# Projecting by tiles of 128 rows, a third bank for the sums at the end, and layer norm in three groups

## The chip, the cores and the metric

One Trainium2 chip, all 8 cores, the same program on each with its own half of one batch entry (512 rows). The metric is the device time in microseconds of the slowest core. Engines: PE is TensorE, PEld its weight loads, DVE is VectorE, ACT is ScalarE, POOL is GpSimd, SP is SyncE, which here only issues DMAs.

## The reference

Two attention layers over the same context (154 rows), cut to what matters:

```python
# layer 0: one head over 256 columns
q = left @ Wq; k = right @ Wk; v = right @ Wv
x = softmax(q @ k.T * 256 ** -0.5) @ v + left
# layer 1: 16 heads of 64, causal mask, output projection, residual, layer norm
Qh, Kh, Vh = heads(x @ W_Q), heads(ctx @ W_K), heads(ctx @ W_V)
attn = softmax(Qh @ Kh.T / sqrt(64) + mask)
out = merge(attn @ Vh) @ W_O
x = x + out
y = (x - mean(x)) * rsqrt(var(x) + 1e-5) * gamma + beta
```

x is (4, 1024, 256), the context (4, 154, 256), all float32.

## The kernel before

Each core has 512 rows, as four tiles (t = 0 to 3) of 128. Layer 0 gives yT, the layer's output with columns on partitions. Layer 1 runs over four groups g of four heads (two pairs p = 2g and 2g + 1) and over the tiles: step s = 4g + t, sixteen in all.

Products of the second layer are made of a high and a low float32r part: a value is copied as `_hi` by ScalarE, and the rest is written as `_lo` by VectorE (for wq and wo by GpSimd), so one product is three matmuls (`product`, line 782). Transposes and the attention times the values are plain float32. The main items of the lists, with what each does:

- `keys g`, `queries p`: projections of context and yT (PE), taken as hi by ScalarE and lo by VectorE. `y m` is the output of layer 0 (two halves m), `y_add m` adds the residual into yT, `y_hi m` and `y_lo m` split it.
- `scores s pair`: scores of two heads in bank scores0 or scores1. `max s pair` on VectorE (with the mask first where t = 0), `exp s pair` on ScalarE, `inverse s` on VectorE, `norm s` on GpSimd (line 355). The next `scores` of that pair needs the exp done.
- `turn s`: transposes of the four heads' probabilities into the bank turned_main, and of the last 26 context rows into turned_tail. `turned_out s` copies turned_main out, by VectorE or ScalarE as the lists say; the next turn needs it. `tail_hi`, `tail_lo` take the tails of a group.
- `attend_tail p`, `attend p` (line 964): probabilities times values for a pair; for the last two pairs they are made in halves of two tiles (`attend_half`, line 996). `attend_hi`, `attend_lo` take the result into cT.
- `keep`: puts yT, transposed back, into the accumulating banks acc0 (tiles 0 and 1) and acc1 (tiles 2 and 3). `project p half` adds pair p's share of the output projection for two tiles. After project 7 of a half, `moments`, `centre`, `deviation` (the root, on ScalarE), `rstd` and `result` make the layer norm of two tiles, and SP sends each tile out.

The table ORDERS (lines 53 to 101) sets the order. It writes out what each of the four engines does in a row; every engine walks its list in order, and waits on semaphores stand inside the functions. A PSUM bank's next user waits until the list's previous user has been read (`free_bank`, from `bank_users`).

Of the kernel before, what the change touches and what calls it, by code (L numbers as in the profile page):

```python
# [7 lines left out]
ACT = mybir.ActivationFunctionType  # L8
# [31 lines left out]

BANKS = ("scores0", "scores1", "acc0", "acc1", "job0", "job1", "turned_main", "turned_tail")
# [18 lines left out]
        attend_tail 0, scores 7 0, attend 0, turn 4, attend_tail 1, scores 7 1, scores 8 0, turn 5,  # L60
        attend 1, scores 8 1, turn 6, scores 9 0, queries 6, scores 9 1, turn 7, project 0 0, scores 10 0,
        project 0 1, scores 10 1, queries 7, turn 8, scores 11 0, project 1 0, project 1 1, scores 11 1,
        turn 9, scores 12 0, attend_tail 2, attend_tail 3, scores 12 1, attend 2, attend 3, scores 13 0,
        turn 10, scores 13 1, project 2 1, turn 11, project 2 0, scores 14 0, project 3 0, scores 14 1,
        attend_tail 4, turn 12, attend_tail 5, attend 4, attend 5, scores 15 0, turn 13, scores 15 1,
        project 4 0, project 3 1, project 5 0, attend_half_tail 6 0, turn 14, attend_half_tail 7 0,
        attend_half 6 0, attend_half 7 0, turn 15, project 6 0, project 7 0, attend_half_tail 6 1,
        attend_half_tail 7 1, attend_half 6 1, attend_half 7 1, project 4 1, project 5 1, project 6 1,
        project 7 1""",
    "scalar": """  # L70
        keys0_out, exp0 0, exp0 1, exp0 2, exp0 3, values0_hi, turn0_hi, keys_hi 0, wq_hi 0, y_hi 0,
        wq_hi 1, y_hi 1, keys_hi 1, keys_hi 2, keys_hi 3, queries_hi 0, wq_hi 2, queries_hi 1, wo_hi 0,
        values_tail_hi, exp 0 0, exp 0 1, values_tail_twice, exp 1 0, exp 1 1, queries_hi 2, values_out 0,
        exp 2 0, exp 2 1, values_out 1, queries_hi 3, exp 3 0, exp 3 1, wq_hi 3, turned_out 1, exp 4 0,
        exp 4 1, queries_hi 4, exp 5 0, exp 5 1, tail_hi 0, exp 6 0, turned_out 3, queries_hi 5, exp 6 1,
        exp 7 0, wo_hi 1, wo_hi 2, exp 7 1, attend_hi 0, exp 8 0, attend_hi 1, exp 8 1, queries_hi 6,
# [15 lines left out]
        max 12 1, attend_lo 2, inverse 11, max 13 0, turned_out 10, inverse 12, max 13 1, attend_lo 3,
        turned_out 11, tail_lo 2, max 14 0, max 14 1, inverse 13, attend_lo 4, max 15 0, turned_out 13,
        inverse 14, attend_lo 5, max 15 1, tail_half_lo 0, inverse 15, attend_half_lo 6 0,
        attend_half_lo 7 0, tail_half_lo 1, moments 0, centre 0, attend_half_lo 6 1, rstd 0,
        attend_half_lo 7 1, result 0, moments 1, centre 1, rstd 1, result 1""",
    "gpsimd": """
        wq_lo 0, wq_lo 1, norm 0, norm 1, wo_lo 0, wq_lo 2, norm 2, wq_lo 3, norm 3, norm 4, norm 5,
# [995 lines left out]
```

## Time and profile before

| what | value |
|---|---|
| time, the two runs | 92.45 and 96.88 us, median 94.67 us |
| profiled execution, its own time | 92.36 us |
| span of its slowest core (core 7) | 90.6 us (all cores 89.2 to 90.6) |
| PE busy | 81.7 us, 90% of the span |
| VectorE busy | 62.1 us, 69% |
| ScalarE busy | 63.4 us, 70% |
| GpSimd busy | 40.3 us, 45% |
| granted TensorE clock, mean of core 7 | 0.987 |

The span runs from a core's first to its last instruction; the time has what lies around it too. Busy shares are over the whole span: an engine with 70% can still hold the others up in a stretch. All times in timelines and chains are microseconds from the start of the span.

### The profile page before, as it was taken

How to read it: one execution, taken by the hardware profiler on the slowest of the kernel's cores; microseconds unless marked ns; L12 is line 12 of the kernel's file. 1: busy time of each engine (PE TensorE's matmuls, PEld its weight loads, DVE VectorE, ACT ScalarE, POOL GpSimd, SP SyncE). 2: the span in 40 equal slices, each digit the busy share in tenths (PEclk: the TensorE clock that was granted, in tenths of full speed). 3: DMA queues.
4: the chain of work that ended last, by engine and by line, in shares of the span. 5: the costliest groups of instructions: out<-in, count | busy, mean ns of one | idle time of the engine just before them, and what ended most of it. 6: DMA issues, size and time to landing. Idle time of an engine off the chain costs nothing.

```text
span 90.6 us, 1656 instructions; the slowest of 8 cores (89.2 to 90.6 us)
## 1 busy us (share of the span) xinstructions
PE 81.7 (90%) x538; PEld 67.0 (74%) x538; DVE 62.1 (69%) x148; ACT 63.4 (70%) x208; POOL 40.3 (45%) x53
## 2 busy tenths in 40 slices
PE   5995998997999999998999999999999999999600
PEld 5974966896788668987765999995699389697500
DVE  1002457799669976968888968978699188279580
ACT  6001457979699999999998789975893967696010
POOL 4999300190000449996047976550294506500000
PEclk9999999999999999999999999999999999999995
DMA  2989999997000000000000000000000000000303
GB/s 47 271 185 292 303 300 376 278 328 275 5 0 4 0 0 0 11 0 0 0 0 0 0 0 7 0 0 0 0 7 0 0 0 0 7 0 0 116 0 116
DMA packets 2744, 6.63 MB, mean 73 GB/s; under 512 B 304, under 2 KB 944, under 8 KB 2736
## 3 DMA queue, kind: packets, MB, share of 16 engines
q1 hardware_dynamic: 2736, 6.54, 23.5%
q8 instruction: 4, 0.07, 0.3%
q14 instruction: 4, 0.03, 0.1%
HBM read 6.01 MB, written 0.52 MB: 72 GB/s over the span
## 4 chain that ended last, share of the span: by engine, by line
PE 89%; DVE 4%; issue 2%; ACT 0%; DVEq 0%
PE scores L782 16%; PE acc L782 15%; PE job L782 12%; PE turned_main L930 8%; PE job L964 6%; PE job L790 6%; PE turned_main L790 4%; PE scores L803 4%; PE turned_tail L790 3%; PE job L996 2%; PE job L941 2%; PE job L943 2%; PE turned_tail L936 2%; PE scores L790 1%; PE acc L790 1%
## 5 line engine op out<-in xcount | busy, mean ns | idle before, releaser
L355 POOL TENSOR_TENSOR probs<-exps,inv_sums 128x512 f32<-128x512 f32 (+1 forms) x32 | 21.7, 702 | 28.8 <-DVE inv_sums L656 28.8
L472 ACT ACTIVATE exps<-scores,neg_max 128x154 f32<-128x154 f32 x64 | 24.2, 389 | 5.4 <-DVE neg_max L650 4.6
L650 DVE TENSOR_REDUCE neg_max<-scores 128x2 f32<-128x308 f32 x32 | 14.9, 474 | 4.4 <-PE scores L782 3.8
L472 ACT ACTIVATION_READ_ACCUMULATOR exps<-scores,neg_max 128x1 f32 x64 | 13.0, 203 | 0.0
L782 PE MATMUL scores<-keys_hi,qT_hi 128*128 128x308 f32 x32 | 11.8, 368 | 0.0
L930 PE MATMUL turned_main<-ident,probs 128*128 128x128 f32 x64 | 9.7, 274 | 0.3 <-DVE pt_main L671 0.3
L782 PE MATMUL scores<-keys_hi,qT_lo 128*128 128x308 f32 x32 | 9.7, 304 | 0.0
L782 PE MATMUL scores<-keys_lo,qT_hi 128*128 128x308 f32 x32 | 9.7, 303 | 0.0
L782 PE MATMUL acc<-wo_hi,cT_hi 128*128 128x256 f32 x32 | 9.3, 291 | 0.0
L930 PEld LDWEIGHTS turned_main<-ident,probs 128*128 128x128 f32 x64 | 7.5, 140 | 2.1 <-POOL probs L355 1.0
L782 PE MATMUL acc<-wo_lo,cT_hi 128*128 128x256 f32 x32 | 8.9, 279 | 0.0
L782 PE MATMUL acc<-wo_hi,cT_lo 128*128 128x256 f32 x32 | 8.9, 279 | 0.0
L570 DVE TENSOR_TENSOR cT_lo<-job,cT_hi 128x512 fp32r<-128x512 f32 (+1 forms) x10 | 5.7, 574 | 4.6 <-ACT cT_hi L384 4.6
L782 PEld LDWEIGHTS scores<-keys_hi,qT_hi 128*128 128x128 f32 x32 | 6.0, 188 | 3.7 <-issue 1.8
L361 POOL TENSOR_TENSOR wq_lo<-wq_raw,wq_hi 128x512 fp32r<-128x512 f32 x4 | 5.1, 1284 | 7.9 <-ACT wq_hi L384 7.9
L671 DVE COPY pt_main<-turned_main 128x512 f32<-128x512 f32 x10 | 6.9, 688 | 0.4 <-PE turned_main L930 0.3
L782 PE MATMUL job<-yT_hi,wq_hi 128*128 128x512 f32 x16 | 6.3, 396 | 0.5 <-issue 0.5
L782 PEld LDWEIGHTS scores<-keys_lo,qT_hi 128*128 128x128 f32 x32 | 6.1, 190 | 0.6 <-issue 0.5
L782 PEld LDWEIGHTS acc<-wo_hi,cT_hi 128*128 128x128 f32 x32 | 6.0, 188 | 0.4 <-issue 0.4
L570 DVE TENSOR_TENSOR qT_lo<-job,qT_hi 128x512 fp32r<-128x512 f32 x8 | 5.5, 683 | 1.3 <-ACT qT_hi L384 1.2
L782 PE MATMUL job<-yT_lo,wq_hi 128*128 128x512 f32 x16 | 6.3, 392 | 0.0
L782 PE MATMUL job<-yT_hi,wq_lo 128*128 128x512 f32 x16 | 6.3, 392 | 0.0
(125 smaller groups left out, 191.3 us busy)
## 6 DMA issues: line engine op xcount, KB each, us to landing
pt_main<-packed_dram SPq DMA_DIRECT2D x4, 512.0 KB, 11.5
wq_raw<-packed_dram SPq DMA_DIRECT2D x2, 512.0 KB, 11.6
wo_raw<-packed_dram SPq DMA_DIRECT2D x2, 512.0 KB, 13.9
x_halves<-packed_dram SPq DMA_DIRECT2D x2, 256.0 KB, 6.7
out_dram<-yT SPq DMA_DIRECT2D x4, 128.0 KB, 2.1
head<-packed_dram SPq DMA_DIRECT2D x1, 416.0 KB, 3.4
wq_s<-packed_dram SPq DMA_DIRECT2D x1, 256.0 KB, 4.0
wv_s<-packed_dram SPq DMA_DIRECT2D x1, 256.0 KB, 8.1
```

The source lines that it names most:

```text
L355: last = pool.tensor_tensor(dst, exps[:, s % RING, :, first:first + width], inv_sums[:, t, :].unsqueeze(2).broadcast_to([P, HG, width]), A ...
L361: return pool.tensor_tensor(dst, whole, hi.bitcast(F32), ALU.subtract)
L472: last = act.activation(exps[:, s % RING, h, :], bank_of("scores", s, pair)[:, a * J:(a + 1) * J], ACT.Exp, bias=neg_max[:, t, h:h + 1], a ...
L570: return dve.tensor_tensor(dst, whole, hi.bitcast(F32), ALU.subtract)
L650: dve.tensor_reduce(neg_max[:, t, 2 * pair:2 * pair + 2], two, AX.X, ALU.max, negate=True)\
L671: dve.tensor_copy(pt_main[:, g % 2, :, t * P:(t + 1) * P], bank_of("turn", s)[:, :].rearrange("p (h n) -> p h n", h=HG)).then_inc(main_out, 1)
L782: last = pe.matmul(dst, a, b, start=start and k == 0 and m == 0, stop=stop and k == n - 1 and m == 2, skip_group_check=not (start and stop))
L790: last = pe.matmul(dst, left(k), right(k), start=k == 0, stop=k == KD - 1, **more)
L803: pe.matmul(bank_of("warm")[:, 0:P], zeros, zeros, start=True, stop=True)
L930: last = pe.transpose(bank_of("turn", s)[:, h * P:(h + 1) * P], probs[:, s % RING, h * JM:(h + 1) * JM], ident[:, :])
L936: pe.transpose(bank_of(*tail)[:, t * P:(t + 1) * P], probs[:, s % RING, HG * JM:], ident[:, :])\
L964: last = pe.matmul(rows[a * DK:(a + 1) * DK, :], v_main[:, (HG * g + h) * DK:(HG * g + h + 1) * DK], pt_main[:, g % 2, h, :], start=False, ...
```

## The change

Three things change, and all four lists of ORDERS with them.

1. `keep` and `project` work on one tile of 128 rows instead of two. `project p half` with two tiles becomes `project p t`.
2. The sums have three places: acc0 for tiles 0 and 1, acc1 for tile 2 alone, and for tile 3 the bank scores1, once the last scores in it have been read. `keep 3` therefore stands late on PE's list, and all eight `project p 3` behind it.
3. The layer norm is made in three groups, tiles 0 and 1, tile 2, tile 3, each as its bank is finished. `result` of the first group also waits until keep 3 has read yT, over which the results are written.

```diff
+ACC_OF = (0, 0, 1, 2)
+NORMS = ((0, 1), (2,), (3,))
...
-        elif kind == "keep":
-            for half in range(2):
-                users[f"acc{half}"].append(("acc", half))
+        elif kind == "keep" and at[0] != 1:
+            users[("acc0", None, "acc1", "scores1")[at[0]]].append(("acc", ACC_OF[at[0]]))
...
-            def moments(half):
-                dve.wait_ge(finished, half + 1)
-                for t in range(2):
-                    dve.bn_stats(stats[:, 2 * half + t, :], sums_of(half)[:, t, :]).then_inc(stats_ready, 1)
...
+            def moments(n):
+                dve.wait_ge(finished[n], len(NORMS[n]))
+                for t in NORMS[n]:
+                    dve.bn_stats(stats[:, t, :], sums_of(t)).then_inc(stats_ready, 1)
...
+            def keep(t):
+
+                if t == 0:
+                    pe.wait_ge(y_out, KD)
+                if t == 3:
+                    free_bank("acc", ACC_OF[t])
+                for m in range(KD):
+                    last = pe.matmul(acc_of(t)[:, m * P:(m + 1) * P], yT[:, m, t * P:(t + 1) * P], ident[:, :],
+                                     is_transpose=True, start=t != 1 and m == 0, stop=False, skip_group_check=True)
+                if t == 3:
+                    last.then_inc(kept, 1)
...
-            def project(p, half):
-
-                pe.wait_ge(c_lo, p + 1 if p < PAIRS - 2 else PAIRS - 2 + 2 * half + p % 2 + 1)
+            def project(p, t):
+
+                pe.wait_ge(c_lo, p + 1 if p < PAIRS - 2 else PAIRS - 2 + 2 * (t // 2) + p % 2 + 1)
                 pe.wait_ge(wo_lo, p // 2 + 1)
-                for t in (2 * half, 2 * half + 1):
-                    done = add_pair(p, t, last=p == PAIRS - 1)
+                done = add_pair(p, t, last=p == PAIRS - 1)
                 if p == PAIRS - 1:
-                    done.then_inc(finished, 1)
+                    done.then_inc(finished[ACC_OF[t]], 1)
```

Of the lists, two lines of PE's as they stand before and now:

```diff
-        values0_tail, turn0 2, turn0 3, keys 0, y 0, y 1, keys 1, keys 2, keys 3, queries 0, queries 1,
+        values0_tail, turn0 2, turn0 3, keys 0, keys 1, y 0, y 1, keys 2, keep 0, keep 1, keys 3,
+        queries 0, queries 1, values_tail, scores 0 0, scores 0 1, queries 2, queries 3, scores 1 0,
...
-        project 4 0, project 3 1, project 5 0, attend_half_tail 6 0, turn 14, attend_half_tail 7 0,
+        project 5 0, project 5 2, project 4 0, turn 14, attend_half_tail 6 0, project 3 1, keep 3,
+        attend_half_tail 7 0, attend_half 6 0, attend_half 7 0, turn 15, project 6 1, project 5 1,
```

**PE behind y 1.** The last four matmuls of layer 0 (y 1), the keys jobs (`<-head,pt_main`), and the first matmuls of queries 0 (`job<-yT_hi,wq_hi`), in the order before:

```order
24 L782 MATMUL acc<-pt_main_hi,v_main_lo 128x512
25 L863 MATMUL acc<-pt_tail,v_tail 128x512
26 L790 MATMUL job<-head,pt_main 128x154 x4
27 L790 MATMUL turned_main<-head,pt_main 128x154 x4
28 L790 MATMUL turned_tail<-head,pt_main 128x154 x4
29 L782 MATMUL job<-yT_hi,wq_hi 128x512
```

And now:

```order
24 L791 MATMUL acc<-pt_main_hi,v_main_lo 128x512
25 L872 MATMUL acc<-pt_tail,v_tail 128x512
26 L799 MATMUL turned_main<-head,pt_main 128x154 x4
27 L887 MATMUL acc<-ident,yT 128x128 x4
28 L799 MATMUL turned_tail<-head,pt_main 128x154 x4
29 L791 MATMUL job<-yT_hi,wq_hi 128x512
```

keys 1 (the first of the three keys rows) went ahead of y 0, and keep 0 and keep 1 (`acc<-ident,yT`) came in between keys 2 and keys 3.

**PE from turn 0 to turn 1.** turn 0 (`turned_main`, `turned_tail`), keep, scores 4 0 and turn 1, before:

```order
80 L930 MATMUL turned_main<-ident,probs 128x128 x4
81 L936 MATMUL turned_tail<-ident,probs 128x128
82 L871 MATMUL acc<-ident,yT 128x128 x8
83 L782 MATMUL scores<-keys_hi,qT_hi 128x308
84 L782 MATMUL scores<-keys_lo,qT_hi 128x308
85 L782 MATMUL scores<-keys_hi,qT_lo 128x308
86 L930 MATMUL turned_main<-ident,probs 128x128 x4
```

And now:

```order
80 L947 MATMUL turned_main<-ident,probs 128x128 x4
81 L953 MATMUL turned_tail<-ident,probs 128x128
82 L791 MATMUL scores<-keys_hi,qT_hi 128x308
83 L791 MATMUL scores<-keys_lo,qT_hi 128x308
84 L791 MATMUL scores<-keys_hi,qT_lo 128x308
85 L947 MATMUL turned_main<-ident,probs 128x128 x4
```

The eight transposes of keep are gone from here; scores 4 0 follows turn 0 at once.

**ScalarE at the end.** From attend_hi 4 and 5 (`cT_hi<-job 128x512 x2`) to the last attend_half_hi, before; `exps` are exp 15 0 and exp 15 1, `pt_tail` are the tail copies of a half, `pt_main` copies of turns:

```order
66 L384 ACTIVATE cT_hi<-job 128x512 x2
67 L472 ACTIVATE exps,sums<-scores,neg_max 128x154 x2
68 L384 ACTIVATE pt_tail<-turned_tail 64x256 x2
69 L472 ACTIVATE exps,sums<-scores,neg_max 128x154 x2
70 L384 ACTIVATE pt_main<-turned_main 128x4x128
71 L384 ACTIVATE cT_hi<-job 128x256 x2
72 L384 ACTIVATE pt_tail<-scores 64x256 x2
73 L384 ACTIVATE pt_main<-turned_main 128x4x128
74 L512 ACT_TABLE_LOAD
75 L512 ACTIVATE deviation<-eps 128x1
76 L384 ACTIVATE cT_hi<-job 128x256 x2
```

And now:

```order
62 L390 ACTIVATE cT_hi<-job 128x512 x2
63 L390 ACTIVATE pt_main<-turned_main 128x4x128
64 L390 ACTIVATE wo_hi<-wo_raw 128x512
65 L478 ACTIVATE exps,sums<-scores,neg_max 128x154 x2
66 L390 ACTIVATE pt_main<-turned_main 128x4x128
67 L390 ACTIVATE pt_tail<-turned_tail 64x256 x2
68 L478 ACTIVATE exps,sums<-scores,neg_max 128x154 x2
69 L518 ACT_TABLE_LOAD
70 L518 ACTIVATE deviation<-eps 128x1
71 L390 ACTIVATE cT_hi<-job 128x256 x2
72 L390 ACTIVATE pt_tail<-scores 64x256 x2
```

turned_out 12, the split of the last part of wo and turned_out 13 came in ahead of the last exps, and the table load of the root moved from behind turned_out 15 to behind exp 15 1, ahead of the first attend_half_hi.

## Rows read from the trace of the kernel before

**Rows 1.** Of the page: the span, and the chain's shares by engine

```profile
span 90.6 us, 1656 instructions; the slowest of 8 cores (89.2 to 90.6 us)
...
PE 89%; DVE 4%; issue 2%; ACT 0%; DVEq 0%
```

**Rows 2.** Timeline of PE, 14 to 42 us: start, duration (us), what, [idle before]

```profile
15.86 0.47 PE L782 MATMUL acc<-pt_main_hi,v_main_hi 128*128 128x512 f32 x1 [0.41 <-issue]
...
21.62 0.47 PE L782 MATMUL job<-yT_hi,wq_hi 128*128 128x512 f32 x1 [0.52 <-issue]
...
41.40 0.63 PE L930 MATMUL turned_main<-ident,probs 128*128 128x128 f32 x4 [0.35 <-DVE pt_main L671]
```

**Rows 3.** Pieces of the chain that ended last: start, duration (us), line, count

```profile
14.40 1.05 PE job L790 x8
...
48.83 1.01 PE job L964 x4
...
70.99 1.87 PE job L964 x8
...
76.55 0.12 PE job L941
...
77.57 1.01 PE job L996 x8
...
82.25 3.02 PE acc L782 x24
```

**Rows 4.** Timeline of all engines behind the last matmul

```profile
85.29 0.76 DVE L698 BATCH_NORM_STATS2 stats<-acc 128x6 f32<-128x256 f32 x2 [1.01 <-PE acc L782]
...
86.23 0.88 DVE L708 SCALAR_TENSOR_TENSOR x_halves<-acc,mean_var,affine_b 128x256 f32<-128x256 f32 x2
...
87.22 0.88 DVE L722 SCALAR_TENSOR_TENSOR yT<-x_halves,rstd,affine_b 128x256 f32<-128x256 f32 x2
```

**Rows 5.** Output DMA issues: duration min/median/max (ns), first to last start (us)

```profile
L328 SPq DMA_DIRECT2D out_dram<-yT x4: 333/380/427, 83.9 to 88.1; - x4
```

**Rows 6.** Timeline of all engines around turn 0 and turn 1

```profile
35.32 0.60 PE L930 MATMUL turned_main<-ident,probs 128*128 128x128 f32 x4
...
35.67 0.39 ACT L472 ACTIVATE exps<-scores,neg_max 128x154 f32<-128x154 f32 x1
...
35.87 1.04 PE L871 MATMUL acc<-ident,yT 128*128 128x128 f32 x8
...
35.96 0.69 DVE L671 COPY pt_main<-turned_main 128x512 f32<-128x512 f32 x1
...
36.66 0.39 PE L782 MATMUL scores<-keys_hi,qT_hi 128*128 128x308 f32 x1
...
37.17 0.60 PE L930 MATMUL turned_main<-ident,probs 128*128 128x128 f32 x4
```

**Rows 7.** Timeline of all engines in the opening

```profile
17.85 2.52 POOL L361 TENSOR_TENSOR wq_lo<-wq_raw,wq_hi 128x512 fp32r<-128x512 f32 x2 [7.92 <-ACT wq_hi L384]
...
18.66 0.69 DVE L610 TENSOR_TENSOR yT<-acc,x_halves 128x512 f32<-128x512 f32 x1
```

**Rows 8.** The two y_lo: duration min/median/max (ns), first to last start (us)

```profile
L570 DVE TENSOR_TENSOR yT_lo<-yT,yT_hi x2: 678/1164/1649, 19.3 to 20.8; 128x512 fp32r<-128x512 f32 x2
```

**Rows 9.** Loads of wq_raw: their issues, and the time to landing (us)

```profile
L305 SPq DMA_DIRECT2D wq_raw<-packed_dram x2: 435/551/667, 3.5 to 6.3; - x2
...
DMA to landing us min/median/max: 10.0/11.6/13.1
```

**Rows 10.** Timeline of ScalarE and GpSimd at the end

```profile
74.84 0.77 ACT L384 ACTIVATE pt_tail<-turned_tail 64x256 fp32r<-64x256 f32 x2
...
75.73 0.39 ACT L472 ACTIVATE exps<-scores,neg_max 128x154 f32<-128x154 f32 x1
...
76.89 1.36 POOL L355 TENSOR_TENSOR probs<-exps,inv_sums 128x512 f32<-128x512 f32 x2 [0.72 <-DVE inv_sums L656]
...
80.74 1.28 ACT L512 ACT_TABLE_LOAD   x1
```

More of the change, by code:

```diff
@@ L60 @@
[L60 to L64, printed above, removed]
@@ new lines @@
+        attend_tail 1, project 0 0, scores 8 1, attend 1, turn 6, scores 9 0, scores 9 1, queries 6,
+        turn 7, scores 10 0, scores 10 1, project 0 1, project 1 2, project 0 2, queries 7, scores 11 0,
+        turn 8, attend_tail 2, scores 11 1, attend 2, scores 12 0, turn 9, scores 12 1, attend_tail 3,
+        turn 10, attend 3, scores 13 0, turn 11, project 2 2, project 1 0, scores 13 1, project 2 0,
+        project 3 0, project 3 2, attend_tail 4, scores 14 0, project 2 1, attend_tail 5, scores 14 1,
@@ new lines @@
+        project 1 3, project 2 3, project 0 3, project 6 3, project 7 3""",
+    "scalar": """
+        keys0_out, exp0 0, exp0 1, exp0 2, exp0 3, values0_hi, wq_hi 0, turn0_hi, keys_hi 0, keys_hi 1,
+        y_hi 0, y_hi 1, wq_hi 1, keys_hi 2, wq_hi 2, wq_hi 3, queries_hi 0, queries_hi 1, keys_hi 3,
+        values_tail_hi, exp 0 0, exp 0 1, values_tail_twice, exp 1 0, exp 1 1, queries_hi 2, queries_hi 3,
+        exp 2 0, exp 2 1, values_out 0, values_out 1, exp 3 0, exp 3 1, wo_hi 0, turned_out 1, exp 4 0,
+        exp 4 1, queries_hi 4, exp 5 0, exp 5 1, tail_hi 0, exp 6 0, queries_hi 5, exp 6 1, exp 7 0,
+        attend_hi 0, exp 7 1, turned_out 5, exp 8 0, exp 8 1, attend_hi 1, turned_out 6, exp 9 0, exp 9 1,
+        queries_hi 6, tail_hi 1, exp 10 0, turned_out 7, exp 10 1, queries_hi 7, turned_out 8, exp 11 0,
+        wo_hi 1, exp 11 1, attend_hi 2, turned_out 9, exp 12 0, exp 12 1, attend_hi 3, tail_hi 2, exp 13 0,
+        exp 13 1, wo_hi 2, exp 14 0, exp 14 1, attend_hi 4, attend_hi 5, turned_out 12, wo_hi 3, exp 15 0,
+        turned_out 13, tail_half_hi 0, exp 15 1, root_table, attend_half_hi 6 0, attend_half_hi 7 0,
+        tail_half_hi 1, turned_out 15, attend_half_hi 6 1, attend_half_hi 7 1, deviation 0, deviation 1,
+        deviation 2""",
@@ L92 @@
[L92 to L96, printed above, removed]
+        inverse 4, queries_lo 4, turned_out 3, max 6 0, tail_lo 0, max 6 1, inverse 5, max 7 0,
@@ L721, in scale_and_shift @@
+            def scale_and_shift(n):
+                dve.wait_ge(rstd_ready, n + 1)
+                if n == 0:
+                    dve.wait_ge(kept, 1)
+                for t in NORMS[n]:
                     dve.wait_ge(centred_ready, t + 1)
```

109 lines of the change are left out of this document (48 added, 61 removed).

## The prediction

> **What bounds the kernel now.** I read the page first: a span of 90.6 us on the slowest core, and a chain of which TensorE (PE) holds 89% [rows 1]. So I next read PE's own timeline for every place where a matmul starts later than the one before it allows. Behind the first 14 us there are only three: y 0 waits 0.41 us at 15.86, queries 0 waits 0.52 us at 21.62, and turn 3 waits 0.35 us at 41.40, 0.5 us counted from start to start [rows 2]. From 41.40 to the last projection PE never waits, and the chain runs through PE alone up to 82.25 + 3.02 = 85.27 us [rows 3]. The rest, 5.3 us, is layer norm of two row tiles side by side, and the last output DMA [rows 4, 5]. The change can win in three places only: the waits of the opening, the wait at turn 3, and the end. All other moves on PE are work that changes place, unless they uncover a wait that the present order hides. The profiled execution took 92.36 us, 1.76 over its span; the sum is made against it. The two runs shown are 92.45 and 96.88, so their median, 94.67, lies halfway between two runs 4.4 apart. I forecast a run like the profiled one and the lower of the two.
>
> **Opening, to queries 0.** PE now does keys 1 ahead of y 0. The eight passes of a keys job take 1.05 us [rows 3], more than the 0.41 us wait, which is thereby covered. At the end of y 1 PE is 0.41 us ahead at most. Behind keys 2 stand keep 0 and keep 1, four of the eight transposes that take 0.79 us in one piece now, from 35.87 to 36.66, and about 0.08 (my estimate) for the switch to the split products behind them [rows 6]: 0.44 us with the share of the switch. They need the second y_add, which started at 18.66 and took 0.69 [rows 7]. VectorE now has keys_lo 0 ahead of both y_adds, and y 1 ends later by the 1.05 - 0.41 of keys 1; I put the end of y_add 1 at 19.5, where PE arrives at 19.35. keys 3 then ends at 19.55 + 0.44 + 1.05, about 21.1. The other condition of queries 0 is y_lo 1. Today the two y_lo took 678 and 1649 ns [rows 8], the slow one while GpSimd's pair of wq_lo ran from 17.85 to 20.37 [rows 7]. In the new order ScalarE makes wq_hi 1 only behind y_hi 1, so wq_lo 1 starts some 0.5 us after y_lo 1 has begun. I take 0.68 for each, so y_lo is done at about 20.9, before keys 3 ends. Queries 0 starts at about 21.15 instead of 21.62: **0.47 us won, with half of keep already done**. Bounds: -0.5 (the second y_lo blocked again, 0.97 more) and 0.9 (both waits gone).
>
> By the Trainium skill, "SBUF — State Buffer", section "Who interferes with whom", a VectorE operation with two SBUF inputs and a GpSimd operation that reads SBUF exclude each other for a whole instruction. The trace agrees with 1649 against 678 ns. If the new order kept such a meeting, queries 0 would start near 22.1 and the sum would lose what the opening gains; without it the sum stands as worked out above.
>
> ScalarE's wq_hi 2 and 3 now stand ahead of queries_hi 0. Their data is issued at 6.3 and lands at most 13.1 us later, 19.4 [rows 9]; ScalarE comes to them at about 21.4. wq_hi 0 ahead of turn0_hi finds its data at 3.5 + 10.0 = 13.5 and is wanted at 14.2; it delays turn0_hi by 0.25 us, hidden behind keys 1. No cost for either.
>
> **Turn 0 and turn 1.** Here keep goes: 0.87 us less PE work between turn 0 (35.32) and scores 4 0 (36.66) [rows 6]. But it hid something. scores 4 0 writes the bank that exp 3 0 reads, and exp 3 0 started at 35.67. From the start of exp 15 1 (75.73) to the start of the norm behind it (76.89) are 1.16 us with a reciprocal between [rows 10]; I take 0.9 for an exp of two heads. So the bank came free at about 36.6, and keep covered exactly this. In the new order everything ahead is 0.47 earlier, queries_hi 3 no longer stands ahead of exp 3 0, and max 3 0 is out at about 35.1; the bank is free at about 36.05. PE is there at 34.85 + 0.55 = 35.4. **A new wait of 0.65 us.** The copy of turn 0 (35.96, 0.69 us [rows 6]) ends at about 36.3 and frees turn 1's bank, hidden behind it. So turn 1 starts at about 36.55 instead of 37.17: 0.47 + 0.87 - 0.65 - 0.08 for a switch, **0.6 us ahead**. Bounds: 0.3 ahead (exp 3 0 no earlier than ScalarE's and VectorE's lists of today let it) and 1.3 (no wait).
>
> **Turn 3.** keep 2 (0.22 us) stands in the 0.5 us wait ahead of turn 3 and is hidden; 0.28 us of waiting stays, since turn 3 hangs on VectorE's copy of turn 2 behind max 5 0. PE stays 0.6 ahead, with a quarter of keep still to do.
>
> **From turn 3 to the end.** The projections cost what they cost: 24 matmuls in 3.02 us [rows 3], 0.38 for one pair and tile, 0.35 inside a run. They are only cut up. attend 2 and attend 3, joined now, stand apart: 2 x 1.01 against 1.87 [rows 3], 0.15, and 0.1 for one more switch of operand kind. keep 3 costs 0.22 and a switch of 0.08. **0.55 us lost**, bounds 0.4 and 0.7. I followed ScalarE's and VectorE's new lists against PE's from turn 3 to scores 15 with these durations and find no wait over 0.1 us.
>
> Tight is what comes behind scores 15 1. exp 15 1 now stands on ScalarE behind turned_out 13 and tail_half_hi 0, and turn 13 comes after scores 15 1. Counted from the end of scores 15 1: project 4 1 (0.35) and turn 13 (0.55) make 0.9, its copy on ScalarE ends at 1.6, the two tail copies (0.77 [rows 10]) at 2.4. Then exp 15 1 starts; from there to the end of norm 15 are 2.52 us today (75.73 to 76.89 + 1.36 [rows 10]). So turn 15 may start at 4.95. PE's own work up to it is five projections (1.75), turns 13 and 14 (1.1), two tails (0.46) and the half attends (1.1 with a switch) [rows 3], project 3 1 (0.35) and keep 3 (0.3): 5.05 us. It fits by 0.1. keep 3 needs exp 15 1, over at 3.3, and is reached at 3.45. The table load of 1.28 us [rows 10] now stands ahead of attend_half_hi 6 0 and ends about when that half attend does. I take nothing for all three, with a bound of 0.6 us.
>
> **The end.** Behind the last matmul stand two statistics from 85.29 (0.76), two centrings from 86.23 (0.88) and two results from 87.22 (0.88) [rows 4]; the last output DMA is issued at 88.1 [rows 5]. With one tile half of each pair goes, 0.38 + 0.09 (the gap before the centrings, halved) + 0.44 + 0.44 = 1.35; the latencies do not halve, and the root on ScalarE is no longer covered by a second centring, 0.25 together. **1.1 us won.** It needs tile 2's norm, some 1.75 us, to be over when tile 3 finishes: six projections stand between, 2.1 us. The output queue's issues take 0.33 to 0.43 us [rows 5] and are free by then. Bounds 0.8 (tile 2 late by 0.3) and 1.2.
>
> **Sum.** PE's end: 85.27 - 0.6 + 0.55 = 85.2. The gain is the end's 1.1. Time: 92.36 - 0.05 - 1.1 = **91.2 us**.
>
> **Rivals.**
> (a) As summed; with its bounds 90.7 to 91.8. Chance 0.5.
> (b) The wait that keep hid does not come out, since ScalarE's list there (queries_hi 3 and both values_out moved) frees exp 3 0 sooner. For it: its scores come 0.47 earlier. Against it: max 3 0 holds exp 3 0 as well. It gives 0.65 more, 90.5, at best 90.0. Chance 0.25.
> (c) The margins of 0.1 us at the end do not hold: keep 3, turn 15 and project 6 1 each wait 0.2 to 0.4; or y_lo 1 is blocked again. Either gives 0.6 to 1.0 back: 92.0. Chance 0.17.
> (d) Slower: ScalarE becomes the bound from turn 12 on. It has turned_out 12 and 13 and the table load ahead of the half attends. Each us that turn 12 or 13 is late puts exp 15 1, norm 15 and turn 15 back by as much. It decides from 0.1 us on and has eaten the gain at 1.2; at 2 us it gives 92.36 - 1.15 + 2.0 = 93.2. Against it: I count 2 us in which ScalarE idles in this stretch. Chance 0.08.
> That the third norm group saves nothing (tile 2 still in VectorE's queue at the end) lies in (a)'s bounds.
>
> **How the numbers follow.** A measurement of this kernel can tell about 2%, 1.85 us, from no change: below 90.5 is faster, above 94.2 slower. (b) lies on the lower line and with the edge of (a) gives 0.25 for faster. (a) and (c) are the same, 0.7. (d) reaches past 94.2 in part, 0.05. The range goes from 90.0, the best of (b), to 93.0, which takes in (c) and much of (d).
>
> **What would show it.** Queries 0 near 21.15 with both y_lo near 0.68; a wait of 0.4 to 0.7 ahead of scores 4 0 and turn 1 near 36.5; turn 3 near 40.8; PE's last matmul ending near 85.2; 1.75 us from the statistics of tile 3 to the last DMA's issue. PE ending 1 us away from 85.2 on either side would make the prediction wrong.

## The result, and the profile after

| what | before | after |
|---|---|---|
| median time | 92.47 us (10 runs, 91.95 to 96.88) | 91.34 us (11 runs, 91.04 to 95.86) |
| ratio after/before, 95% interval | | 0.988, 0.985 to 0.991 |
| profiled execution, its own time | 92.36 us | 91.11 us |
| span of the slowest core | 90.6 us | 89.3 us (all cores 88.3 to 89.3) |

The change is worth 1.1 us, 1.2%. The forecast was 91.2 us. The ratio leaves out five slow runs, of 95.19 us and more, in which, as far as a trace shows them, single cores are late in the opening; the last section shows where.

Each core starts its real work up to 1 us earlier or later than the others, so I compare stages from a mark of the kernel's own: the first matmul of scores0 0, which reads the tile mix (`scores<-mix,x_halves`). From there on most cores of one kernel agree within a few hundredths of a microsecond (PE's end in the kernel before: 76.06 to 76.21). The numbers are starts less that mark, "PE's end" the end of its last matmul, taken from PE's and SP's timelines of all eight cores, as medians (us):

| kernel | queries 0 | turn 0 | scores 4 0 | turn 1 | turn 3 | turn 15 | PE's end | last output DMA |
|---|---|---|---|---|---|---|---|---|
| before | 12.47 | 26.14 | 27.48 | 27.98 | 32.21 | 69.36 | 76.10 | 78.97 |
| changed | 11.92 | 25.58 | 26.92 | 27.42 | 31.68 | 68.03 | 76.17 | 78.00 |
| two norm groups | 11.92 | 25.60 | 26.94 | 27.44 | 31.70 | 68.03 | 76.17 | 79.05 |
| before's order, new end | 12.47 | 26.14 | 27.48 | 27.98 | 32.25 | 69.16 | 77.26 | 79.08 |
| keeps behind turn 0 | 11.92 | 25.58 | 26.93 | 27.43 | 31.68 | 68.02 | 76.16 | 77.99 |
| wq_hi 1 early | 12.25 | 25.90 | 27.24 | 27.74 | 32.00 | 68.33 | 76.47 | 78.29 |
| wq_hi 0 later | 11.71 | 25.38 | 26.72 | 27.22 | 31.48 | 67.82 | 75.96 | 77.78 |
| two spare copies | 11.92 | 25.59 | 26.93 | 27.43 | 31.69 | 68.99 | 77.14 | 78.96 |
| queries 4 in the wait | 11.71 | 25.38 | 27.32 | 27.74 | 31.94 | 68.28 | 76.42 | 78.24 |

Read the first two rows: 0.55 us won by queries 0, kept to turn 3 (0.53), given back by PE's end (76.17 against 76.10), and 1.05 us won behind it (1.82 us from PE's end to the last DMA's issue, 2.88 before). PE finishes when it did; only layer norm is shorter.

Of the page, the span and the chain's shares:

```profile
span 89.3 us, 1674 instructions; the slowest of 8 cores (88.3 to 89.3 us)
...
PE 69%; ACT 16%; DVE 5%; DMA 4%; issue 3%; ACTq 0%
```

ScalarE has come into the chain with 16%, where it had 0% [rows 1]. The pieces of the chain say where:

```profile
30.01 1.59 ACT exps L478 x8
31.60 0.97 ACT qT_hi L390 x2
32.57 1.53 ACT exps L478 x8
34.10 0.97 ACT v_main L390 x2
35.13 0.86 ACT exps L478 x4
36.13 0.66 PE scores L791 x3
```

These lie back to back on ScalarE until exp 3 0 frees the bank for scores 4 0 at 36.13. VectorE's max 3 0, which exp 3 0 needs too, ends at 35.04, and ScalarE's copy ahead of exp 3 0 at 35.07: either alone would have held exp 3 0 to about its start at 35.13, and no run separates the two. PE's timeline from 14 to 42 us, the places that answer to [rows 2] and [rows 6]:

```profile
19.67 0.66 PE L887 MATMUL acc<-ident,yT 128*128 128x128 f32 x4 [0.22 <-DVE yT L616]
...
36.13 0.38 PE L791 MATMUL scores<-keys_hi,qT_hi 128*128 128x308 f32 x1 [0.63 <-ACT exps L478]
...
40.38 0.38 PE L887 MATMUL acc<-ident,yT 128*128 128x128 f32 x2
40.89 0.63 PE L947 MATMUL turned_main<-ident,probs 128*128 128x128 f32 x4
```

The waits ahead of y 0 and queries 0 are gone, a small one stands ahead of keep 0, and a new one of 0.63 us ahead of scores 4 0. keep 2 fills part of the wait ahead of turn 3: from its start to turn 3's are 0.51 us, of which two transposes need about 0.22. The two y_lo (durations min/median/max in ns) both took the short time, and GpSimd's wq_lo 1 starts at 20.88, when the second of them has 0.13 us left; neither is measurably longer for it:

```profile
L576 DVE TENSOR_TENSOR yT_lo<-yT,yT_hi x2: 683/688/693, 19.7 to 20.3; 128x512 fp32r<-128x512 f32 x2
```

```profile
20.88 1.29 POOL L367 TENSOR_TENSOR wq_lo<-wq_raw,wq_hi 128x512 fp32r<-128x512 f32 x1 [4.64 <-ACT wq_hi L390]
```

Around turn 15, all engines (it answers to [rows 10]):

```profile
74.61 0.39 ACT L478 ACTIVATE exps<-scores,neg_max 128x154 f32<-128x154 f32 x1
...
75.48 1.28 ACT L518 ACT_TABLE_LOAD   x1
...
75.75 1.36 POOL L361 TENSOR_TENSOR probs<-exps,inv_sums 128x512 f32<-128x512 f32 x2 [1.38 <-DVE inv_sums L662]
...
76.23 1.08 PE L1012 MATMUL job<-pt_main,v_main 128*64 128x256 f32 x8
...
76.93 0.82 ACT L390 ACTIVATE cT_hi<-job 128x256 fp32r<-128x256 f32 x2
77.24 0.66 PE L947 MATMUL turned_main<-ident,probs 128*128 128x128 f32 x4
```

Norm 15 ends at 75.75 + 1.36 = 77.11, turn 15 starts at 77.24 behind the half attends, which issue until then: the margin is 0.1 us and it held. The table load ends at 76.76, ahead of attend_half_hi 6 0 at 76.93.

The end, VectorE and ScalarE behind the last matmul at 85.11 (ends 85.40), which answers to [rows 4]:

```profile
84.75 0.48 DVE L731 SCALAR_TENSOR_TENSOR yT<-x_halves,rstd,affine_b 128x256 f32<-128x256 f32 x1
85.43 0.43 DVE L705 BATCH_NORM_STATS2 stats<-scores 128x6 f32<-128x256 f32 x1 [0.19 <-PE scores L791]
85.89 0.18 DVE L708 BATCH_NORM_AGGREGATE mean_var<-stats 128x2 f32<-128x6 f32 x1
86.11 0.29 ACT L526 ACTIVATE deviation<-mean_var,eps 128x1 f32<-128x1 f32 x1 [1.66 <-DVE mean_var L708]
86.11 0.49 DVE L716 SCALAR_TENSOR_TENSOR x_halves<-scores,mean_var,affine_b 128x256 f32<-128x256 f32 x1
86.51 0.15 DVE L723 RECIPROCAL rstd<-deviation 128x1 f32<-128x1 f32 x1
86.70 0.48 DVE L731 SCALAR_TENSOR_TENSOR yT<-x_halves,rstd,affine_b 128x256 f32<-128x256 f32 x1
```

Tile 2's result (84.75) is over 0.2 us before tile 3's statistics begin. Of each pair of [rows 4] one is left. The output DMAs, issue durations and landing times (ns, us), beside [rows 5]:

```profile
L334 SPq DMA_DIRECT2D out_dram<-yT x4: 332/340/427, 83.2 to 87.2; - x4
...
DMA to landing us min/median/max: 1.7/1.8/1.8
```

### The profile page after: what moved, and what is told of

Read it like the earlier page. It is cut to its first block, busy times and chain, and to the rows that moved or that the text cites. A ratio compares the mean times of both kernels' runs of the same rounds, so it can differ in the third digit from the quotient of the medians.

```text
span 89.3 us, 1674 instructions; the slowest of 8 cores (88.3 to 89.3 us)
## 1 busy us (share of the span) xinstructions
PE 82.1 (92%) x538; PEld 67.0 (75%) x538; DVE 59.9 (67%) x146; ACT 65.1 (73%) x212; POOL 40.5 (45%) x53
## 4 chain that ended last, share of the span: by engine, by line
PE 69%; ACT 16%; DVE 5%; DMA 4%; issue 3%; ACTq 0%
PE scores L791 16%; PE acc L791 10%; PE job L791 9%; PE turned_main L947 8%; PE job L981 7%; ACT exps L478 6%; DMA head<-packed_dram 4%; PE job L799 4%; ACT v_tail_hi L390 3%; PE job L1012 2%; PE job L960 2%; PE job L958 2%; ACT keys_hi L390 2%; PE turned_tail L953 2%; PE scores L799 1%
## 5 line engine op out<-in xcount | busy, mean ns | idle before, releaser
L791 PE MATMUL acc<-wo_hi,cT_hi 128*128 128x256 f32 x24 | 7.0, 291 | 0.0
L791 PE MATMUL acc<-wo_lo,cT_hi 128*128 128x256 f32 x24 | 6.7, 280 | 0.0
L791 PE MATMUL acc<-wo_hi,cT_lo 128*128 128x256 f32 x24 | 6.7, 279 | 0.0
L367 POOL TENSOR_TENSOR wo_lo<-wo_raw,wo_hi 128x512 fp32r<-128x512 f32 x4 | 5.1, 1286 | 3.3 <-ACT wo_hi L390 3.3
L390 ACT ACTIVATE cT_hi<-job 128x512 fp32r<-128x512 f32 (+1 forms) x10 | 5.1, 512 | 2.0 <-PE job L1012 1.9
L981 PE MATMUL job<-pt_main,v_main 128*64 128x512 f32 x24 | 6.3, 613 | 0.0
```

The costliest lines, as they stand in the source:

```text
L367: return pool.tensor_tensor(dst, whole, hi.bitcast(F32), ALU.subtract)
L390: return act.activation(dst, src, ACT.Copy, scale=scale)
L791: last = pe.matmul(dst, a, b, start=start and k == 0 and m == 0, stop=stop and k == n - 1 and m == 2, skip_group_check=not (start and stop))
L981: last = pe.matmul(rows[a * DK:(a + 1) * DK, :], v_main[:, (HG * g + h) * DK:(HG * g + h + 1) * DK], pt_main[:, g % 2, h, :], start=False, ...
```

## Experiments

Twelve runs, one kernel among them twice, each timed beside the kernel before. Of ORDERS the lines whose items change are shown, in places wrapped otherwise than in the file.

**1. Layer norm in two groups again.**

```diff
-NORMS = ((0, 1), (2,), (3,))
+NORMS = ((0, 1), (2, 3))
...
-                dve.wait_ge(finished[n], len(NORMS[n]))
+                dve.wait_ge(finished[n], 2 if n == 0 else 1)
+                if n == 1:
+                    dve.wait_ge(finished[2], 1)
```

The first run:

> The changed kernel, but tiles 2 and 3 are normed together as one group again, once both their banks are finished; all else as changed. My theory (the whole gain is the third norm group's 1.1 us at the end): PE's last matmul stays at about 85.4, the stretch from there to the last output DMA goes back from 1.55 to about 2.8 us, and the time is 1.1 to 1.3 us over the changed kernel's 91.34, ratio to the kernel before 1.00. Rival (the gain comes from the new order and the projections by tiles): the time stays near 91.4, ratio 0.99.

The items of the third group go from ScalarE's and VectorE's lists too. The times scatter from 92.48 to 96.71 us (median 95.42, 6 runs), five of six above 95, so they give no ratio. The same kernel was run again:

> The changed kernel with layer norm in two groups again (tiles 0 and 1, then tiles 2 and 3 together once both are summed); PE's list, the banks and all else as changed. The earlier run of this kernel gave no ratio, but its trace showed PE ending where the changed kernel's does and the last output DMA issued 2.88 us later (1.82 in the changed kernel). My theory (the whole gain of the end comes from the third group): 1.05 us more than the changed kernel by that, and 0.3 more for the last two output transfers, which now come together; time like the kernel before, ratio 0.998 to 1.004. Rival (the gain comes from another place, the third group only moves work): a ratio near 0.988 as for the changed kernel.

Median 92.61 us, ratio 1.0016 (0.9995 to 1.0036), 12 runs. PE ends where it does in the changed kernel, and the last DMA is issued 2.88 us later, where the changed kernel has 1.82 (the 1.55 of the first expectation is too short). VectorE and SP at the end of its core 4, where the last matmul starts at 85.01:

```profile
86.67 0.48 DVE L716 SCALAR_TENSOR_TENSOR x_halves<-scores,mean_var,affine_b 128x256 f32<-128x256 f32 x1
87.06 0.15 DVE L723 RECIPROCAL rstd<-deviation 128x2 f32<-128x2 f32 x1
87.25 0.88 DVE L731 SCALAR_TENSOR_TENSOR yT<-x_halves,rstd,affine_b 128x256 f32<-128x256 f32 x2
87.77 0.81 SPq L332 DMA_DIRECT2D out_dram<-yT  x2
```

The pairs are back. 1.0016 against 0.988 is 1.25 us: the whole gain of the change hangs on the third norm group. 1.05 us is the shorter chain of VectorE and ScalarE. The 0.2 us left is within the intervals; the last transfer may have part in it. From its issue to the end of the span are 2.1 to 2.2 us in the kernels that send one tile last, 2.2 and 2.3 in the two runs of this one, 2.5 in the kernel before (medians over cores).

**2. The new end with the order of before.** The lists of before, except that each `project p half` is written as tiles, the tile-3 ones stand behind turn 15, project 4 2 stands ahead of it, keep is three items behind turn 0 and keep 3 stands behind turn 14.

```diff
-        turn 7, project 0 0, scores 10 0, project 0 1, scores 10 1, queries 7,
+        turn 7, project 0 0, project 0 1, scores 10 0, project 0 2, scores 10 1, queries 7,
...
-        attend_half_tail 7 1, attend_half 6 1, attend_half 7 1, project 4 1, project 5 1, project 6 1,
+        attend_half_tail 7 1, attend_half 6 1, attend_half 7 1, project 5 2, project 0 3, project 6 2,
```

> The lists of the kernel before, with only the end changed: keep 0, 1 and 2 stay behind turn 0, keep 3 goes behind turn 14, tile 3's projections go last, the norm is in three groups. The waits of the opening and of turn 3 are the old ones. My theory: PE ends near 85.3 to 85.6, the end saves 1.1, ratio 0.988 to 0.99, no worse than the changed kernel, since the new opening gave back at scores 4 0 what it won. Rival (the new order carries part of the gain): ratio 0.993 to 1.0.

Ratio 0.9983 (0.9956 to 1.0010), 12 runs: missed. The end saves its 1.05 us as in the changed kernel, but PE ends 1.16 us later than before. Four tile projections moved from the middle to behind turn 15 and one the other way, three on balance (1.05 us). Behind it they cost 1.05 us more and 0.3 on top; ahead of it, turn 15 came only 0.20 us earlier, not 1.05. One place is in PE's timeline:

```profile
64.90 0.28 PE L790 MATMUL acc<-wo_hi,cT_lo 128*128 128x256 f32 x1
65.32 0.66 PE L946 MATMUL turned_main<-ident,probs 128*128 128x128 f32 x4
```

The turn starts 0.42 us behind a matmul that needs 0.12: the second half of the projection that stood there had covered 0.3 us of a wait. Between scores 11 1 and scores 15 1 PE stays 0.55 to 0.56 us ahead of before, though a third tile projection leaves this stretch. That is the one wait I traced; keep 3 (0.2 us), which stood behind turn 0 before, comes on top, and the rest I put down to single tiles in alternation, without having followed it place by place. So the rewritten order from turn 3 on is worth something by itself: 0.61 us lost there in the changed kernel, 1.12 here (from turn 3 at +0.04 to the end at +1.16). Which of its moves does it was not tried.

**3. keep 0, 1 and 2 behind turn 0, in the new wait.**

```diff
-        values0_tail, turn0 2, turn0 3, keys 0, keys 1, y 0, y 1, keys 2, keep 0, keep 1, keys 3,
+        values0_tail, turn0 2, turn0 3, keys 0, keys 1, y 0, y 1, keys 2, keys 3,
...
-        scores 1 1, values 0, scores 2 0, scores 2 1, values 1, scores 3 0, scores 3 1, turn 0, scores 4 0,
+        scores 1 1, values 0, scores 2 0, scores 2 1, values 1, scores 3 0, scores 3 1, turn 0,
+        keep 0, keep 1, keep 2, scores 4 0,
```

> The changed kernel with keep 0, 1 and 2 put back behind turn 0. My theory: scores 4 0 is held by its bank (exp 3 0), so the three keeps (0.66 us) fall into the 0.63 us wait that the changed kernel has there. scores 4 0 starts at about 36.1 as now, queries 0 at about 21.05 (y_lo holds it), turn 3 stays near 40.9 with 0.5 us of waiting ahead of it. Time within 0.1 us of the changed kernel, ratio 0.987 to 0.990. Rival (work is work; PE has no room there): 0.4 to 0.66 us slower, ratio 0.993 to 0.995.

Ratio 0.9897 (0.9833 to 0.9961), too wide to tell it from the changed kernel, but every stage is within 0.02 us of it. PE's timeline of core 7:

```profile
34.84 0.82 PE L886 MATMUL acc<-ident,yT 128*128 128x128 f32 x6
35.63 0.39 PE L790 MATMUL scores<-keys_hi,qT_hi 128*128 128x308 f32 x1
```

Six transposes stand in the wait now, and scores 4 0 comes no later: the bank's wait covers them all. Queries 0 is no earlier without the two keeps ahead of it. So it waits for y_lo, not for PE: moving keep into the opening gained nothing; it cost nothing either.

**4. wq_hi 0 behind keys_hi 0 on ScalarE,** where the kernel before had it.

```diff
-        keys0_out, exp0 0, exp0 1, exp0 2, exp0 3, values0_hi, wq_hi 0, turn0_hi, keys_hi 0, keys_hi 1,
+        keys0_out, exp0 0, exp0 1, exp0 2, exp0 3, values0_hi, turn0_hi, keys_hi 0, wq_hi 0, keys_hi 1,
```

> The changed kernel with ScalarE's wq_hi 0 behind keys_hi 0 instead of ahead of turn0_hi. My theory: turn0_hi starts 0.3 to 0.5 us earlier, with it keys_hi 0, keys_lo 0 and both y_adds; keep 0's wait of 0.35 us in the opening shrinks to under 0.1, queries 0 starts at about 20.85 instead of 21.11, and 0.25 us stay to the end: ratio about 0.985, time 91.1. Rival (something later, scores 4 0 behind ScalarE's full stretch, takes it back): queries 0 earlier, time as the changed kernel.

Ratio 0.9871 (0.9812 to 0.9931), too wide to show 0.2 us; the stages show it. Queries 0 starts 0.21 us earlier, and so do all stages up to PE's end. The delay of turn0_hi that the prediction put down as hidden behind keys 1 was not hidden. VectorE in the changed kernel:

```profile
17.33 0.97 DVE L629 SCALAR_TENSOR_TENSOR keys_lo<-job,keys_hi 64x308 fp32r<-64x308 f32 x2 [0.60 <-ACT keys_hi L390]
18.33 1.29 DVE L616 TENSOR_TENSOR yT<-acc,x_halves 128x512 f32<-128x512 f32 x2
```

keys_lo 0 waits 0.60 us for ScalarE's keys_hi 0, and the two y_add, and behind them y_lo, follow keys_lo 0 without a pause. What delays keys_hi 0 delays queries 0.

**5. wq_hi 1 ahead of y_hi 0 on ScalarE, so that GpSimd meets y_lo.**

```diff
-        y_hi 0, y_hi 1, wq_hi 1, keys_hi 2, wq_hi 2, wq_hi 3, queries_hi 0, queries_hi 1, keys_hi 3,
+        wq_hi 1, y_hi 0, y_hi 1, keys_hi 2, wq_hi 2, wq_hi 3, queries_hi 0, queries_hi 1, keys_hi 3,
```

> The changed kernel with one item moved on ScalarE's list: wq_hi 1 stands ahead of y_hi 0 and y_hi 1, where ScalarE idles 0.9 us, and no longer behind them. So GpSimd's wq_lo 1 comes to run while VectorE makes y_add and y_lo. My theory (a GpSimd operation on SBUF and a VectorE operation with two SBUF inputs hold each other up, which made y_lo 1649 ns in the kernel before): one y_lo takes 1.0 to 1.6 us instead of 0.69, queries 0 starts 0.3 to 0.9 us later than in the changed kernel, time 0.3 to 0.9 us more, ratio 0.991 to 0.998. Rival (y_lo was long for another reason, such as a wait counted into it): both y_lo stay at 0.69 us, queries 0 does not move by more than 0.1 us, ratio 0.988.

Ratio 0.9905 (0.9882 to 0.9927), all stages 0.30 to 0.33 us later. All engines of core 1, and the group of y_lo:

```profile
18.45 1.29 DVE L615 TENSOR_TENSOR yT<-acc,x_halves 128x512 f32<-128x512 f32 x2
19.03 1.28 POOL L366 TENSOR_TENSOR wq_lo<-wq_raw,wq_hi 128x512 fp32r<-128x512 f32 x1 [2.67 <-ACT wq_hi L389]
```

```profile
L575 DVE TENSOR_TENSOR yT_lo<-yT,yT_hi x2: 679/852/1025, 19.8 to 20.8; 128x512 fp32r<-128x512 f32 x2
```

wq_lo 1 runs to 20.31. y_lo 0, begun at 19.84, ends 1025 ns later, at 20.87: 0.56 us behind GpSimd. In the kernel before the long y_lo ended about as far behind the end of GpSimd's pair (19.3 + 1.65 against 20.37 [rows 7, 8]). y_add, which reads a PSUM bank and only one SBUF tensor, ran at the same time as wq_lo 1 and kept its 0.64 us. By the Trainium skill, "SBUF — State Buffer", section "Who interferes with whom", a VectorE instruction with two SBUF inputs contends with a GpSimd one that reads SBUF, and one with at most one SBUF input does not. The trace agrees on both: 1025 against 679 ns, and 0.64 us as ever.

**6. Two spare copies on ScalarE ahead of tail_half_hi 0.** Rival (d), made by hand.

```diff
-        turned_out 13, tail_half_hi 0, exp 15 1, root_table, attend_half_hi 6 0, attend_half_hi 7 0,
+        turned_out 13, spare 0, spare 1, tail_half_hi 0, exp 15 1, root_table, attend_half_hi 6 0,
...
+                elif kind == "spare":
+                    act.wait_ge(c_hi, 6)
+                    copy(spare[:, at[0], :], cT[0][:, 0, :].bitcast(F32))
```

> The changed kernel with two spare copies of 128x512 on ScalarE, 0.4 to 0.65 us each, ahead of tail_half_hi 0 and exp 15 1; nothing reads what they write. This is rival (d) of the prediction, made by hand: ScalarE late by about 1 us at the end. My theory (margin of about 0.1 us ahead of keep 3 and turn 15): exp 15 1, norm 15 and turn 15 are late by the copies less ScalarE's idle time there (0 to 0.2 us), PE waits ahead of keep 3 or turn 15 for 0.7 to 1.0 us in all, the last matmul ends as much later, ratio 0.995 to 0.999. Rival (a wider margin than I counted): PE's last matmul ends less than 0.4 us later, ratio below 0.992.

Ratio 0.9983 (0.9959 to 1.0007), 12 runs, PE's end 0.97 us later. All engines of core 1:

```profile
77.95 1.16 ACT L391 ACTIVATE spare<-cT_hi 128x512 f32<-128x512 f32 x2
...
78.99 0.78 ACT L391 ACTIVATE pt_tail<-turned_tail 64x256 fp32r<-64x256 f32 x2
...
79.79 0.39 ACT L479 ACTIVATE exps<-scores,neg_max 128x154 f32<-128x154 f32 x1
79.87 0.39 PE L962 MATMUL job<-pt_tail,v_tail_hi 128*128 128x256 f32 x1 [0.47 <-DVE pt_tail L580]
...
80.93 1.36 POOL L362 TENSOR_TENSOR probs<-exps,inv_sums 128x512 f32<-128x512 f32 x2 [2.40 <-DVE inv_sums L666]
...
82.34 0.66 PE L951 MATMUL turned_main<-ident,probs 128*128 128x128 f32 x4
```

From the start of the copies to the start of the tail copies behind them are 1.04 us; the two overlap the next operation by the rest of their 1.16. Turn 15 comes 0.96 us later than in the changed kernel, and here right behind norm 15 (82.34 against its end at 82.29). So less than 0.1 us is absorbed, and the rest is paid in full. Rival (d)'s slope is real, about one for one from 0.1 us on; its condition, a late turn 12 or 13, did not come up.

**7. queries 4 in the wait ahead of scores 4 0** (together with the move of experiment 4).

```diff
-        scores 1 1, values 0, scores 2 0, scores 2 1, values 1, scores 3 0, scores 3 1, turn 0, scores 4 0,
-        turn 1, scores 4 1, queries 4, scores 5 0, turn 2, scores 5 1, keep 2, turn 3, scores 6 0,
+        scores 1 1, values 0, scores 2 0, scores 2 1, values 1, scores 3 0, scores 3 1, turn 0, queries 4,
+        scores 4 0, turn 1, scores 4 1, scores 5 0, turn 2, scores 5 1, keep 2, turn 3, scores 6 0,
```

> The changed kernel with two moves: wq_hi 0 behind keys_hi 0 on ScalarE (which by itself started queries 0 0.21 us earlier and ended PE 0.21 earlier), and on PE queries 4 ahead of scores 4 0, into its wait of 0.63 us, instead of behind scores 4 1. queries 4 is six matmuls, 1.39 us. My theory (PE is the bound and the wait is simply lost time): the wait at scores 4 0 goes, turn 1 starts 0.75 us later, but turn 2 starts 0.6 us earlier than with the first move alone; PE's last matmul ends 0.3 to 0.6 us earlier still, ratio 0.981 to 0.985. Rival (ScalarE and VectorE are the bound in this stretch, with ScalarE busy without a break up to scores 4 0): max 4 and exp 4 come later by as much as scores 4 0 does, the wait returns ahead of turn 2, turn 3 or scores 6 0, and PE ends where it did with the first move alone, ratio 0.986 to 0.988.

Ratio 0.9903 (0.9871 to 0.9934); PE ends 0.46 us later than with the move of experiment 4 alone. My theory missed, and on the far side of the rival. PE and ScalarE of core 1:

```profile
35.63 0.30 PE L790 MATMUL scores<-keys_hi,qT_hi 128*128 128x308 f32 x1
...
37.35 0.39 ACT L477 ACTIVATE exps<-scores,neg_max 128x154 f32<-128x154 f32 x1
...
38.25 0.41 PE L790 MATMUL scores<-keys_hi,qT_hi 128*128 128x308 f32 x1 [1.07 <-ACT exps L477]
```

scores 4 0 came 0.60 us later, and scores 5 0, in the same bank, waits for exp 4 0: 2.62 us from one to the other, through mask, max and exp. queries 4 had been the filler of that round. In this run the round of a scores bank, and not PE's work, sets the pace here: 1.07 us of PE stand idle in it. The six transposes of experiment 3 fitted into the 0.63 us ahead of scores 4 0; the 1.39 us of queries 4 did not.

**8. Matmuls of zeros in the opening's waits.** For what the last section tells. The ranges matter here as much as the medians.

```diff
+            def fill():
+                for _ in range(2):
+                    pe.matmul(bank_of("warm")[:, 0:P], zeros, zeros, start=True, stop=True)
...
                     keys_first()
+                    fill()
                 elif kind == "mix":
                     mix_first()
+                    fill()
```

> The changed kernel with four matmuls of zeros (128x128, the same as those ahead of keys0) added in the opening: two behind keys0 and two behind mix, where PE waits 0.61 and 0.57 us for a copy; nothing reads what they write. The traces so far show the eight matmuls of keys0 starting 0.25 or 0.26 us apart on some cores and 0.13 apart on others, from a point between 4 and 7 us from which they are 0.13 apart for good; on five of 80 cores the double spacing lasts to 12 or 16 us. My theory (the waits of PE in the opening put off or undo the full pace): with the waits filled no core shows the double spacing behind the first matmuls of mix, and the stretch from mix to keys 0 is 5.1 us on every core; the lowest times stay within 0.3 us of the changed kernel's, ratio 0.985 to 0.990. Rival (what decides the pace has nothing to do with these waits): the long double spacing still comes up on one core in 16, ratio the same.

> The changed kernel with the four matmuls of zeros in the opening, and with wq_hi 0 behind keys_hi 0 on ScalarE, the one move that ended PE earlier (0.21 us) in the runs so far. It is the version that the experiments point to. My theory: 0.2 us less than with the four matmuls alone, ratio 0.983 to 0.988. Rival: the fillers cost what the move brings, ratio 0.988 or above.

> The changed kernel with one matmul of zeros ahead of keys0 instead of seven, so that PE idles from about 1.8 us until the first data lands at about 4 us. My theory (PE's own work ahead of a moment is what brings the full pace): keys0 and mix run at the double spacing on every core, 1.1 us or more later than at full pace, and the double spacing lasts beyond mix on most cores, time 2 to 5 us more than the changed kernel. Rival (the pace does not hang on the zeros): ratio 0.985 to 0.990.

> The kernel before, with the four matmuls of zeros in the opening and nothing else. With them the changed kernel gave six runs of 91.18 to 91.55 us and, with wq_hi 0 moved, six of 90.81 to 91.93, where the kernel before gave ten of 92.35 to 96.05 beside them. My theory (the fillers end the long stretch at the double spacing, whatever stands behind the opening): no run above 93.5, lowest time as without them, ratio 0.995 to 1.001. Rival (the twelve runs were luck): the fillers change nothing, and several of the runs are above 94, as about two in five are of the kernel before.

| kernel | median (range), runs | ratio (95%) |
|---|---|---|
| changed, fillers | 91.37 (91.18 to 91.55), 6 | 0.9863 (0.9815 to 0.9912) |
| changed, fillers, wq_hi 0 later | 91.01 (90.81 to 91.93), 6 | 0.9833 (0.9777 to 0.9889) |
| changed, one warming matmul, not seven | 95.45 (94.98 to 96.23), 6 | 1.030 (1.024 to 1.037) |
| before, fillers | 92.56 (92.22 to 93.73), 12 | 0.9994 (0.9952 to 1.0036) |

The first three share ten runs of the kernel before, 92.35 to 96.05; the fourth has seventeen, 92.17 to 96.74. The first three went as I expected. Of the fourth I had expected no run above 93.5; three are at 93.51 to 93.73, none near 94. The second has the lowest median of this study, but its interval overlaps those of the first and of the changed kernel; its stages up to PE's end are 0.2 us earlier, as in experiment 4.

## Why the prediction was right, and where it missed

The time was right, 91.2 against 91.34, and so was its main term. That it came so close is in part luck: the stages saved 0.97 us where 1.15 was forecast, and the last transfer, which the sum left out, ended sooner behind its issue. Step by step, in the prediction's order:

- **Opening.** 0.47 us was forecast at queries 0, 0.55 measured. Both y_lo were short, as said, and experiment 5 shows that this hangs on where GpSimd's wq_lo 1 stands. The long one in the kernel before was the first of the two (begun at 19.3 [rows 8]), not the second, as the bound has it. And two steps of the way there failed. keep 0 and 1 were not worth anything there (experiment 3): y_lo sets queries 0. And the delay of turn0_hi by wq_hi 0 was costed at nothing, with keys 1 as its cover; it cost 0.21 us (experiment 4). I had looked at what PE waits for, and not at what VectorE's y_add waits for through keys_lo 0.
- **Turn 0 and turn 1.** The wait of 0.65 us ahead of scores 4 0 was 0.63, turn 1 0.56 us ahead against 0.6. But two misses cancel in this 0.6. Taking keep away was to bring 0.87 - 0.65 - 0.08 = 0.14 us; it brought nothing: from turn 0 to scores 4 0 are 1.34 us in both kernels, and with the keeps put back (experiment 3) it is 1.35. The 0.56 us is the opening's 0.55, carried along, where 0.47 was forecast. Rival (b), the wait not coming out, did not happen. It is a wait for the round of one scores bank, behind max 3 0 and exp 3 0; the one longer piece of work tried in it, queries 4 in experiment 7, lost by it.
- **Turn 3.** 0.28 us of waiting was forecast behind keep 2; 0.51 from its start, less about 0.22 for its two transposes, is 0.29. PE is 0.53 us ahead.
- **From turn 3 to the end.** 0.55 us was to be lost, 0.61 was. The bounds (0.4 to 0.7) held, and no wait came up. The attends apart show in the chain of the changed kernel as 1.01 us each, as said; how the rest divides between keep 3 and switches was not traced. What the prediction had no word for is that the order matters as well: in the old order, where attend 2 and 3 stay joined, single tiles cost 1.12 us (experiment 2), with a covered wait of 0.3 uncovered in the one place traced.
- **Behind scores 15 1.** Margin 0.1 us counted, 0.1 measured, and experiment 6 confirms it: of 1.04 us by which ScalarE was put back there, 0.96 came through to turn 15. Rivals (c) and (d) did not happen.
- **PE's end.** -0.05 was forecast and +0.08 came (stage table).
- **The end.** 1.1 us against 1.05, shown by experiment 1. I left the last transfer out; in the profiled executions it ended 0.4 us sooner behind its issue (from issue to the end of the span 2.1 against 2.5, medians over cores). The times, 1.13 us apart in their medians, don't bear out both savings in full, and the kernel before with fillers has 2.4.

## What to carry to other kernels

Splitting the last step so that only a small piece hangs behind the last matmul pays when the earlier piece's chain fits under the work that is left: 1.05 us of 2.88 here, and it was the whole gain. Smaller units cost on the way there: in an order tuned for large ones they can uncover waits, so cost the cut-up order by its waits and not only by its instructions. Before putting work into a wait, ask what the waiting instruction starts: here a wait for a bank's round held 0.6 us of transposes for nothing, and 1.39 us of projections cost more than they saved.

## What the runs showed of the hardware

The scatter of this kernel's times has its place in the first 16 us. PE's timeline of two cores of one execution, core 0 and then core 1 of the kernel with two spare copies:

```profile
4.42 1.31 PE L803 MATMUL job<-head 128*128 128x154 f32 x8
6.35 1.29 PE L803 MATMUL job<-keys,wq_s 128*128 128x154 f32 x8 [0.61 <-ACT keys L391]
8.21 1.32 PE L803 MATMUL scores<-mix,x_halves 128*128 128x154 f32 x8 [0.57 <-DVE mix L584]
```

```profile
5.05 2.42 PE L803 MATMUL job<-head 128*128 128x154 f32 x8 [0.64 <-DMA head<-packed_dram]
8.08 2.39 PE L803 MATMUL job<-keys,wq_s 128*128 128x154 f32 x8 [0.61 <-ACT keys L391]
11.04 2.42 PE L803 MATMUL scores<-mix,x_halves 128*128 128x154 f32 x8 [0.57 <-DVE mix L584]
```

```profile
5.00:8.00 3.00, 2.42 (x8) 2.04 (x8) 0.00 (x0) 0.43 (x1) 3.00 (x5) 1.00 1.03 247
```

The same eight matmuls take 1.31 us on one core and 2.42 on the other, 0.13 us from start to start against 0.25 to 0.26. That is about the ratio of TensorE's two levels, 2.4 and 1.2 GHz, and I read it so; yet the granted clock in the last fence (core 1, the stretch from 5 to 8 us; after the busy times of five engines comes the clock) reads 1.00 at the low pace. By the Trainium skill, "TensorE: Matmul & The Clock Gate", section "What's actually happening", the low level is the default and activity releases it, and its section "Seeing it yourself" warns that the recorded clock events can't be fully trusted. The trace agrees with both: 0.21 us apart at first and 0.11 later, as the next paragraph tells, and a record of 1.00 beside 2.42 us.

Every core profiled with them starts at the low pace: the seven matmuls of zeros ahead of keys0 (fourteen records in the trace) start 0.21 us apart. The same matmuls of zeros behind keys0 and mix, in the first run of experiment 8, start 0.11 apart once the pace is full. On most cores the low pace ends within keys0 or right behind it. On 26 of the 80 cores profiled without fillers and with all seven it lasted through keys0, and on 5 of these into scores0 and beyond. Those five had spans of 93.3 to 94.4 us, where no other of the 80 had over 91.1, and the four executions that had such a core took 95.06 to 96.25 us, the other six 91.11 to 92.84. Of 155 timed runs of the kernels before and after and of experiments 1 to 7, 60 took over 93.9 us; that a core at the low pace stands behind each of them is likely from the profiled ones, and not shown.

PE's own pauses of about 0.6 us behind keys0 and behind mix seem to matter to it. With matmuls of zeros in them none of 24 runs took over 93.9 us, where 7 of 27 runs of the kernel before, in the same rounds, did. The cores profiled with them can't decide it: none of 24 kept the low pace into scores0, but only 3 of these had it through keys0. With one matmul of zeros ahead of keys0, and a pause of 2.2 to 3.4 us behind it, all eight cores kept it, and the median was 95.45 us against the changed kernel's 91.34. What decides on a given core when the pace rises stays open.
